# Gate and up of a feed-forward block with seven block products instead of eight

### What is the reference?

```python
# attention: x is (16, 2048, 1024), 16 heads
q = elu(x @ Wq.T) + 1; k = elu(x @ Wk.T) + 1; v = x @ Wv.T
KV = einsum('bshd,bshe->bhde', k, v)
out = einsum('bshd,bhde->bshe', q, KV) / (einsum('bshd,bhd->bsh', q, k.sum(1))[..., None] + 1e-6)
x = layernorm(x + out.reshape(B, S, D) @ Wo.T)
# feed-forward: w_gate, w_up (3072, 1024) and w_down (1024, 3072) are int32, dequantised by 1/127
h = silu(x @ wg.T) * (x @ wu.T)
out = layernorm(x + h @ wd.T)
```

### Which lines change?

Gate and up are computed by blocks. For each pair of 128-row chunks of a weight, the two halves of the inputs (512 each) and two halves of the tokens (512 each) make a 2x2 by 2x2 block product. Seven products of four matmuls each (28) take the place of eight (32), on sums and differences of the blocks. A pass now holds 1,024 tokens (four passes), and a block b is the gate (b even) or the up (b odd) of two chunks. The sums of weights are made once, in the projections (`pair_casts` on ScalarE, `pair_sums` on VectorE and GpSimd), and stored as seven parts per block; the sums of ln1 are made by VectorE before each pass (`ln_sums`). Three of the products are copied out of their PSUM bank (`snap`) while a further product is added to each bank; GpSimd (`gu_sums`) and VectorE (`c22_f`, `c11`) combine them into the four result blocks, then silu and `h_mul` make h. The ring of weights holds three blocks of 7x128x512 bf16. Beside this, `ln1` is stored to HBM and read back for the residual, attention's second matrix waits in HBM until its turn, all of O's first 1,024 tokens come before the first pass, and the order of D and O changes to that of sixteen groups.

```diff
+SUP = 1024
+NS = TOKENS // SUP
+CPS = SUP // 128
+NBLK = NM
...
+W_PART = {3: 0, 4: 1, 1: 2, 2: 3, 5: 4, 6: 5, 7: 6}
+PAIR_AFTER = {2: (2, 4, 6, 8, 10), 3: (2, 4, 6, 8, 10), 4: (2, 4, 6, 8, 10),
+              5: (1, 4, 6), 6: (1, 4, 6), 7: (1, 4, 6)}
...
+OD_ORDER = (("D", 0), ("O", 0), ("D", 1), ("O", 1), ("O", 2), ("D", 2), ("O", 3), ("D", 3),
+            ("O", 4), ("O", 5), ("D", 4), ("O", 6), ("O", 7), ("D", 5), ("D", 6), ("D", 7))
...
+        def ln_operand(i, j):
+            if i in (1, 6, 7):
+                return ln_sum[:, {1: 0, 6: 1, 7: 2}[i], j, :]
+            half, tok = {2: (0, 0), 3: (0, 1), 4: (1, 0), 5: (1, 1)}[i]
+            return ln1T[:, 4 * half + j, tok * 512:(tok + 1) * 512]
...
+            def load_pair(k):
+                p, gi = divmod(k, 2)
+                if k >= 2:
+                    e.wait_ge(act_pair, k - 1)
+                else:
+                    e.wait_ge(pool_w, 6 + 2 * k)
+                for i in range(2):
+                    e.dma_start(wst_slot(2 * (k % 2) + i, False), wi_imgs[("wgi", "wui")[gi]][2 * p + i]
+                                ).then_inc(pair_there(k, i)[0], 16)
+            def store_pair(k):
+                e.wait_ge(act_pair, k + 1)
+                e.wait_ge(pool_pair, k + 1)
+                e.wait_ge(dve_pair, k + 1)
+                e.dma_start(scr_gu[k], (wbf_a, wbf_b)[k % 2][:].rearrange("p a b -> p (a b)")
+                            ).then_inc(d_wbf[k % 2], 16)
...
+            def load_block(t, b):
+                n = NBLK * t + b
+                if n >= NRING:
+                    e.wait_ge(*done("Y", *divmod(n - NRING, NBLK)))
+                elif b < 2:
+                    e.wait_ge(*done("A", 1, NJ - 1))
+                else:
+                    e.wait_ge(*freed("Q", NT - 1, CPT - 1))
+                    e.wait_ge(d_wbf[1], 16 * NBLK // 2)
                 if t == 0:
-                    for k in (2 * m, 2 * m + 1):
-                        e.wait_ge(d_wbf[k % NSTG], 16 * (k // NSTG + 1))
-                if t or m >= 4:
-                    e.wait_ge(*(done("G", t, m - 4) if m >= 4 else done("G", t - 1, NM - 4 + m)))
-                else:
-                    e.wait_ge(*done("A", 1, NJ - 1))
-                e.dma_start(wgu[:, m % 4, :], scr_gu[m]).then_inc(d_gu[m % 4], 16)
+                    e.wait_ge(d_wbf[b % 2], 16 * (b // 2 + 1))
+                e.dma_start(ring(n).rearrange("p a b -> p (a b)"), scr_gu[b]).then_inc(d_gu[n % NRING], 16)
...
+            for t in range(NS):
+                for b in range(NBLK):
+                    if t and b == 0:
+                        store_out(t - 1, CPS - 2)
+                        store_out(t - 1, CPS - 1)
+                    if b + NRING < NBLK:
+                        load_block(t, b + NRING)
+                    if t == 0 and b < 8:
+                        load_wd(16 + b)
+                    if t and b == 2:
...
-            def gu_group(t, m):
-                out, sem = claim("G", t, m)
-                if m == 0:
-                    for r in range(2):
-                        e.wait_ge(d_lt[r], 16 * 2 * (t + 1))
-                e.wait_ge(d_gu[m % 4], 16 * (6 * t + m // 4 + 1))
-                for gi in range(2):
-                    for j in range(NJ):
-                        mm = e.matmul(out[:, gi * 512:(gi + 1) * 512],
-                                      wgu[:, m % 4, gi * D + j * 128:gi * D + (j + 1) * 128],
-                                      ln1T[:, j, :], start=(j == 0), stop=(j == NJ - 1))
-                mm.then_inc(sem, 1)
+            def gu_product(n, out, i, add=False):
+                for j in range(4):
+                    mm = e.matmul(out, ring(n)[:, W_PART[i], j * 128:(j + 1) * 128],
+                                  ln_operand(i, j), start=(j == 0 and not add), stop=(j == 3),
+                                  skip_group_check=True)
+                return mm
+            def gu_block(t, b):
+                n = NBLK * t + b
+                xw, x_sem = claim("X", t, b)
+                if b == 0:
+                    e.wait_ge(dve_lsum, 4 * (t + 1))
+                e.wait_ge(d_gu[n % NRING], 16 * (n // NRING + 1))
+                gu_product(n, xw[:, 0:512], 1).then_inc(pe_snap, 1)
+                yz, y_sem = claim("Y", t, b)
+                gu_product(n, yz[:, 0:512], 2).then_inc(pe_snap, 1)
+                gu_product(n, yz[:, 512:1024], 3).then_inc(pe_snap, 1)
+                gu_product(n, xw[:, 512:1024], 6).then_inc(pe_m6, 1)
+                e.wait_ge(act_snap, 3 * n + 1)
+                gu_product(n, xw[:, 0:512], 7, add=True).then_inc(x_sem, 1)
+                e.wait_ge(act_snap, 3 * n + 2)
+                gu_product(n, yz[:, 0:512], 4, add=True).then_inc(pe_c21, 1)
+                e.wait_ge(act_snap, 3 * n + 3)
+                gu_product(n, yz[:, 512:1024], 5, add=True).then_inc(y_sem, 1)
...
+            def pair_sums(k):
+                a11, a22, a12, a21 = w_quarters(k)
+                e.wait_ge(act_pair, k + 1)
+                e.tensor_tensor(w_out(k, 6), a21, a11, ALU.subtract)
+                e.tensor_tensor(w_out(k, 7), a12, a22, ALU.subtract).then_inc(dve_pair, 1)
...
+            def ln_sums(t, c):
+                for g in (CPS * t + c, CPS * t + c + CPT):
+                    e.wait_ge(d_lt[g % NLN], 16 * (g // NLN + 1))
+                if t == 0 and c == 0:
+                    e.wait_ge(d_as, 16)
+                lo, hi = slice(c * 128, (c + 1) * 128), slice(512 + c * 128, 512 + (c + 1) * 128)
+                b11, b12 = ln1T[:, 0:4, lo], ln1T[:, 0:4, hi]
+                b21, b22 = ln1T[:, 4:8, lo], ln1T[:, 4:8, hi]
+                e.tensor_tensor(ln_sum[:, 0, :, lo], b11, b22, ALU.add)
+                e.tensor_tensor(ln_sum[:, 1, :, lo], b11, b12, ALU.add)
+                e.tensor_tensor(ln_sum[:, 2, :, lo], b21, b22, ALU.add)
+                e.tensor_tensor(b12, b12, b22, ALU.subtract)
+                e.tensor_tensor(b21, b21, b11, ALU.subtract).then_inc(dve_lsum, 1)
...
-            def h_fin(t, m):
-                p, u = place["G", t, m]
-                e.wait_ge(act_silu, NM * t + m + 1)
-                e.scalar_tensor_tensor(h_fm[:, m, :], ps[p][:, 512:1024], INV127,
-                                       silu_b[:, m % 2, :], ALU.mult, ALU.mult
-                                       ).then_inc(pair_free[p], 1)
+            def c22_f(t, b):
+                n = NBLK * t + b
+                px, py, uy = place["X", t, b][0], *place["Y", t, b]
+                s = snaps(b)
+                e.wait_ge(pool_e, n + 1)
+                e.wait_ge(pe_m6, n + 1)
+                e.tensor_tensor(s[:, 0, :], ps[px][:, 512:1024], s[:, 0, :], ALU.add
+                                ).then_inc(dve_c22, 1)
+                if b % 2 == 0:
+                    e.wait_ge(act_silu, 3 * (n // 2) + 1)
+                e.wait_ge(pe_c21, n + 1)
+                e.tensor_tensor(s[:, 1, :], ps[py][:, 0:512], s[:, 2, :], ALU.add
+                                ).then_inc(dve_f, 1)
+                e.wait_ge(pair_done[py], uy + 1)
+                e.wait_ge(dve_f, n + 1)
+                e.tensor_tensor(s[:, 1, :], s[:, 1, :], ps[py][:, 512:1024], ALU.subtract
+                                ).then_inc(dve_g, 1)
+            def c11(t, b):
+                n = NBLK * t + b
+                px = place["X", t, b][0]
+                s = snaps(b)
+                e.wait_ge(dve_g, n + 1)
+                e.tensor_tensor(s[:, 1, :], ps[px][:, 0:512], s[:, 1, :], ALU.add
+                                ).then_inc(pair_free[px], 1)
+            def h_mul(t, b, i, src):
+                m, tok = b - 1 + i // 2, i % 2
+                return e.scalar_tensor_tensor(h_row(m, slice(tok * 512, (tok + 1) * 512)), src,
+                                              INV127, silu_b[:, i, :], ALU.mult, ALU.mult)
+            def gu_results(t):
+                steps = [(CPS * (t + 1) + c, step) for c in range(CPS) for step in range(NORM_STEPS)
+                         ] if t + 1 < NS else []
+                for b in range(0, NBLK, 2):
+                    c22_f(t, b)
+                    c11(t, b)
+                    for g, step in steps[:2]:
+                        normalise(g, step)
+                    steps = steps[2:]
+                    c22_f(t, b + 1)
+                    py = place["Y", t, b + 1][0]
+                    s = snaps(b + 1)
+                    gate = (NBLK // 2) * t + b // 2
+                    if t == 0 and b == NBLK // 2:
+                        e.wait_ge(pool_w, NJ + NM)
+                        for c in range(CPT):
+                            e.wait_ge(d_qst[c], 16 * NT)
+                    e.wait_ge(act_silu, 3 * gate + 1)
+                    h_mul(t, b + 1, 2, ps[py][:, 0:512]).then_inc(dve_h, 1)
+                    e.wait_ge(*freed("Y", t, b))
+                    h_mul(t, b + 1, 1, ps[py][:, 512:1024]).then_inc(pair_free[py], 1)
+                    c11(t, b + 1)
```

(178 more changed lines are left out.)

586 lines of the change are left out of this document (307 added, 279 removed), and 7 rows, old and new, of the table o.

### What did one profiled run look like?

The page is one execution under the profiler, slowest core; times in us unless marked ns, Lnnn a source line. Parts: engine busy times, 40 slices in busy tenths (PEclk is TensorE's granted clock), DMA queues, the critical chain, the costliest instruction groups (busy, mean ns, idle before and its releaser), DMA issues.

```text
span 1482.1 us, 19387 instructions; the slowest of 8 cores (1479.8 to 1482.1 us)
## 1 busy us (share of the span) xinstructions
PE 1454.5 (98%) x6810; PEld 668.6 (45%) x6948; DVE 667.1 (45%) x914; ACT 264.5 (18%) x341; POOL 217.0 (15%) x202
## 2 busy tenths in 40 slices
PE   6999999999999999999999999999999999999998
PEld 2444444444444444444444444444444444444443
DVE  2764446737443544454344435443544354353213
ACT  4422233324221012002200210121012002200210
POOL 3724435652110000000000000000000000000000
PEclk9999999999999999999999999999999999999999
DMA  9967868778996266328533753564266427524421
GB/s 297 305 208 227 251 210 284 219 201 225 283 283 182 64 196 177 118 60 228 183 105 89 214 166 86 149 188 140 65 208 179 114 81 207 164 85 113 145 70 57
DMA packets 140399, 252.95 MB, mean 171 GB/s; under 512 B 75664, under 2 KB 75664, under 8 KB 140304
## 3 DMA queue, kind: packets, MB, share of 16 engines
q1 hardware_dynamic: 135696, 243.31, 55.4%
q10 hardware_dynamic: 4608, 8.39, 1.5%
HBM read 197.13 MB, written 37.75 MB: 158 GB/s over the span
## 4 chain that ended last, share of the span: by engine, by line
PE 97%; DMA 1%; issue 1%; DVE 1%; SPq 0%; ACT 0%; DVEq 0%; POOLq 0%; ACTq 0%
PE ps L568 45%; PE ps L581 22%; PE ps L491 19%; PE ps L554 7%; PE ps L601 2%; PE ps L518 1%; PE ps L635 1%; DMA w_stage<-wk 1%; PE ps L592 1%; PE ps L541 0%; DVE texp L744 0%; SPq L290 0%; ACT texp L970 0%; SPq L296 0%; DVE q_stage L746 0%
## 5 line engine op out<-in xcount | busy, mean ns | idle before, releaser
L568 PE MATMUL ps<-ln1T,wgu 128*128 128x512 bf16 x3010 | 661.1, 379 | 3.3
L568 PEld LDWEIGHTS ps<-ln1T,wgu 128*128 128x128 bf16 x3072 | 300.6, 98 | 362.5
L581 PE MATMUL ps<-wd_sb,h_fm 128*128 128x512 bf16 x1459 | 323.2, 379 | 1.5
L870 DVE SCALAR_TENSOR_TENSOR h_fm<-ps,silu_b 128x512 bf16<-128x512 f32 x192 | 132.7, 691 | 398.8 <-ACT silu_b L1011 398.8
L1011 ACT ACTIVATE silu_b<-ps,consts 128x512 bf16<-128x512 f32 x192 | 131.9, 687 | 913.9 <-PE ps L568 913.9
L581 PEld LDWEIGHTS ps<-wd_sb,h_fm 128*128 128x128 bf16 x1488 | 145.6, 98 | 175.5
L1119 POOL TENSOR_TENSOR stats<-stats,consts 128x1 f32<-128x1 f32 x64 | 35.2, 549 | 1021.1 <-DVE stats L808 1012.4
L554 PE MATMUL ps<-a_mat,q_fm 128*128 128x512 bf16 x502 | 113.9, 379 | 0.6
L491 PE MATMUL ps<-wq_sb,xT 128*128 128x512 bf16 x499 | 112.3, 379 | 0.7
L833 DVE SCALAR_TENSOR_TENSOR outb<-ps,ln_bf 128x1024 f32<-128x1024 f32 x31 | 38.0, 1225 | 147.9 <-PE ps L581 147.9
L491 PE MATMUL ps<-wv_sb,xT 128*128 128x512 bf16 x436 | 99.3, 379 | 2.0 <-DVE k_tm L746 1.2
(11 more groups left out here) (62 smaller groups left out, 658.6 us busy)
## 6 DMA issues: line engine op xcount, KB each, us to landing
wgu<-scr_gu SPq DMA_DIRECT2D x192, 512.0 KB, 3.9
x_f<-x SPq DMA_DIRECT2D x32, 512.0 KB, 5.3
out<-outb SPq DMA_DIRECT2D x31, 512.0 KB, 3.0
wst<-wgi SPq DMA_DIRECT2D x24, 512.0 KB, 6.4
wst<-wui SPq DMA_DIRECT2D x24, 512.0 KB, 6.6
scr_gu<-wbf SPq DMA_DIRECT2D x48, 256.0 KB, 6.9
wst<-wdi SPq DMA_DIRECT2D x24, 512.0 KB, 7.0
xt_stage<-xt SPq DMA_DIRECT2D x18, 512.0 KB, 6.6
```

The source lines that it names most:

```text
L568: mm = e.matmul(out[:, gi * 512:(gi + 1) * 512], wgu[:, m % 4, gi * D + j * 128:gi * D + (j + 1) * 128], ln1T[:, j, :], start=(j == 0), st ...
L581: mm = e.matmul(out[:, hl * 512:(hl + 1) * 512], h_fm[:, m, c * 128:(c + 1) * 128], wd[:, m, hl * 512:(hl + 1) * 512], start=(m == 0), sto ...
L870: e.scalar_tensor_tensor(h_fm[:, m, :], ps[p][:, 512:1024], INV127, silu_b[:, m % 2, :], ALU.mult, ALU.mult).then_inc(pair_free[p], 1)
```

### How fast was the old version?

| | |
|---|---|
| time, median of 3 runs | 1482.63 us (1482.4 to 1483.11) |
| the profiled execution's own time | 1483.64 us |
| its span (slowest core) | 1482.1 us |
| TensorE matmul busy | 1454.5 us (98%), 6,810 recorded |
| VectorE busy | 667.1 us (45%) |
| ScalarE busy | 264.5 us (18%) |
| GpSimd busy | 217.0 us (15%) |
| DMA | 252.95 MB, mean 171 GB/s |

### What was expected?

TensorE was taken to bound the kernel: 83 us fewer matmuls leave 1,400 us, plus 38 us (some 20 loop stalls, about 10 down-weight casts, about 8 projections) gives 1,438 us, range 1,412 to 1,470.

### Faster or slower?

Run time went up by 3.9%.

The changed kernel takes 1540.15 us (median of 4 runs, 1538.18 to 1547.21) where the kernel before takes 1482.58 us: a ratio of 1.0393, 95% interval 1.0363 to 1.0423. It is slower by 58 us.

A forecast was written before the change was run, and what follows sets the result against it.

The forecast's parts named there:

- The gain of 83 us on TensorE: In gate and up: 384 of 3,072 matmuls taken out, 0.216 us each, 83 us, all on the path.
- its 1,400 us: Whole kernel: the time left once the 83 us of matmuls are gone, before any added stalls.
- 8 us for the projections: Projections: transfers grow from 229 GB/s towards 290 and the exponentials' engine waits for weights, about 8 us.
- 30 us for the passes: Passes of gate and up: some 20 us of loop stalls, about 10 us for casts of late down weights.
- the loop in the passes: Per pair of blocks: 12.8 us through three engines against 12.1 of matmuls; about 0.6 us stall in three passes of twelve.
- the last pass, forecast with little: Last pass of gate and up: little stall, as it has no normalising.
- the forecast's reason for a slower kernel: In the loop of the passes: VectorE and GpSimd slow each other, so it takes 14 us; slower given 0.08.
- down weights in the first pass: First pass: GpSimd casts down weights whose loads are issued late, which holds up its sums, about 10 us.
- The forecast's strongest case for a slower kernel: Passes: a loop of 14 us costs 91 us over 48 pairs, giving about 1,495 us; slower given 0.08.

### Why was the prediction wrong?

The forecast was 1,438 us, within 1,412 to 1,470, and faster with a chance of 0.9. The kernel takes 1,540 us and is slower.

**The main cause.** The gain of 83 us on TensorE is there, and two chains of waits through the other engines and the DMA queue took more than it gave. In the stage between the first group of attention's output and the first product of gate and up, the slowest core needs 138.8 us for 73.7 us of matmuls (+65 us; the median core 127.8). In the four passes the matmuls take 580 us and the passes 651 (+71 us). Ten more microseconds went in the projections. Beside its 1,400 us the forecast had 8 us for the projections with that stage, where 75 came, and 30 us for the passes, where 71 came. With nothing but the order of four things changed, in the two places, the kernel takes 1,474 us in two runs, 9 us less than before the change: the stage then takes about 100 us, the passes 157, 153, 153 and 151.

**Right: what the change takes off TensorE.** The forecast had 384 matmuls fewer, at 0.216 us each, give 83 us. With GpSimd's combining sums cut to 64 of 512 columns, the passes with no wait for down weights take 145.0 us each, which is 672 x 0.216 us. At full clock the price of a matmul held, and in those passes TensorE is the path.

**Right in kind, too small: the loop in the passes.** The forecast found the loop (copies of the up block, two sums on GpSimd, eight operations and a normalising step on VectorE, three more of the next gate block, a silu, the next copies) and put it at 12.8 us against 12.1 of matmuls. It takes 13.4 to 13.5 us in the second and third pass, which have normalising, and 12.6 in the last, where 12.8 less the normalising step of 1.1, 11.7, had been reckoned. By the turns of the second and third pass, in the mean, the largest mis-sized term is GpSimd's: 3.05 us for its two sums and the gap between them, where 2.28 had been reckoned. The handovers take 0.47 us together, where the forecast had set them off against overlaps; VectorE takes 8.3 us (8.7 reckoned) and ScalarE 1.66 (1.85). In the last pass GpSimd takes 2.67, the handovers 0.46, VectorE 7.80 (7.59) and ScalarE 1.66. GpSimd's sums had been put at 1.14 us each, from half of a twice as wide one. They take 1.26 to 1.29, and the first of the up block 1.60 in the mean of the third pass. By groups of GpSimd's instructions (count, busy us, mean ns), the third pass of the changed kernel:

```profile
L1446 POOL TENSOR_TENSOR snap_u<-snap_u 128x512 f32<-128x512 f32 x12 | 19.2, 1601 | 70.9 <-ACT snap_u L1287 70.9
```

And its last pass, which has no normalising:

```profile
L1446 POOL TENSOR_TENSOR snap_u<-snap_u 128x512 f32<-128x512 f32 x12 | 15.2, 1267 | 60.3 <-ACT snap_u L1287 60.3
```

Moving the normalising step into VectorE's idle time, out of the loop, took 8 us off each pass that has one. So 0.6 us of stall per turn was forecast and 1.35 came (161.2 / 12 - 12.09), and the last pass, forecast with little, lost 6 us. That GpSimd and VectorE slow each other, the forecast's reason for a slower kernel, is part of this: one of GpSimd's sums takes 2.23 us beside a product of VectorE, and two of VectorE's products take 2.01 us beside a sum, 1.28 with the sums cut. How much of the loop that is by itself, no run shows.

**Right in kind, too small: down weights in the first pass.** GpSimd's wait for weights whose loads are issued late was put at 10 us. The first pass takes 16 to 20 us more than the second. With the loads left out and the casts kept it takes 3 to 4 us more, so the late loads are 13 to 16 us. Issued three blocks ahead, they leave a first pass of 156.3 to 157.8 us, 3 to 5 above the second, which is what the casts cost alone.

**The step that failed: the stage before the first pass.** The forecast charged the whole stretch of projections with "about 8 us", for more traffic and for ScalarE's wait for weights. The part up to the first output group lost 10.4 us on the slowest core, near what was expected (the transfers rose from 229 to 258 GB/s, not to 290). But the forecast never looked at the order of issue in the stage behind it, and put its wait at nothing. There GpSimd's root of group c's layer norm stands behind the cast of a down weight; the load of that weight is issued by a queue that first waits for the layer norm of group c-1; and the layer norm waits for the root. In three of the eight turns a second wait in the same queue ends later: the reload of a q waits for a transposed transfer of 10 us, and the transposes of ln1 stand behind it. Nothing can run ahead: a turn takes 12 to 14.5 us, and the last 23. VectorE stands for 59.0 us before eight layer norms, for roots of 0.55 us each. In the kernel before, most casts took weights whose loads had been issued a turn earlier, and TensorE had no idle time in the stage. The proof is a swap: with the root before the casts, all work kept, the stage falls from a median of 127.8 to 106.2 us over the cores and the kernel to 1,517 us. With the reload of q also issued later the stage takes about 100 us. Then the DMA engines are at 97%, and without the loads of down weights it takes 90. The last 16 us over the matmuls no run takes apart; in that run's trace they are TensorE's waits for VectorE at the start of the stage (7.2 us on core 0) and for the last sums of ln1 (4.0 us), and a slower clock behind them.

**The clock made it worse.** The forecast took 0.216 us for every matmul. From 340 to 480 us, which holds most of that stage, the granted clock is 0.83 in the mean, between the levels of 1.2 and 2.4 GHz. The last groups of that stage in TensorE's timeline of the changed kernel:

```profile
438.75 8.75 PE L611 MATMUL ps<-wq_sb,xT 128*128 128x512 bf16 x32 [2.56 <-DVE q_stage L886]
461.48 6.20 PE L611 MATMUL ps<-wq_sb,xT 128*128 128x512 bf16 x16 [13.97 <-DVE q_stage L886]
473.26 1.87 PE L686 MATMUL ps<-ln_sum,ring_a 128*128 128x512 bf16 x4 [5.58 <-DVE ln1T L990]
```

After a wait of 14 us, sixteen matmuls take 6.20 us instead of the 3.6 us of groups at full clock. TensorE is busy for 87.0 us of this stage for 73.7 us of matmuls: some 13 of the 65 us are the slower clock. It goes with the waits: in the stage the mean granted clock is 1.00 with no idle time in the kernel before, 0.96 with 11.9 us idle without the loads of down weights (core 0), 0.92 with 22.0 us idle with the root first and the reload of q later (core 2), and 0.84 with 51.8 us idle here.

**The way to the slower side.** The forecast's strongest case for a slower kernel was a loop of 14 us in all 48 pairs (its 1,400 and 91 make 1,491 us, not 1,495). In the last three passes single turns reach 14.0 us, but the means are 13.4, 13.5 and 12.6; the passes alone would have left a gain of 12 us. Slower came from somewhere that the forecast had not put a price on.

### What carries over to other kernels?

When a kernel's matmuls get fewer, read each engine's program as one list and ask, for every wait in it, what stands behind that wait: an instruction that only shares the queue (a cast before a root, a reload before a transpose) can close a chain in which the engines mostly wait. Price a loop through several engines turn by turn against the time of the matmuls it feeds, and take out of it whatever may run elsewhere; VectorE at 83% busy cost nothing where GpSimd's sums were cut, while a loop 1.3 us too long cost 16 us a pass. A stage that used to have its loads issued a turn ahead is worth a look of its own when the loads are re-ordered.

### What did the hardware show that was not expected?

GpSimd's sums of 128x512 in f32 take 1.26 us alone and 2.23 us where VectorE runs a product of two operands in SBUF at the same time (third pass of the changed kernel):

```profile
1112.02 1.22 DVE L924 TENSOR_TENSOR prod<-q_ld,ksum_all 128x1024 f32<-128x1024 bf16 x1
1112.12 2.23 POOL L1446 TENSOR_TENSOR snap_u<-snap_u 128x512 f32<-128x512 f32 x1 [5.54 <-ACT snap_u L1287]
```

Beside a reduction of one operand the like sum takes 1.27 us. VectorE in an earlier turn of the same pass:

```profile
1099.16 1.22 DVE L928 TENSOR_REDUCE z_f<-prod 128x16 f32<-128x1024 f32 x1
```

And GpSimd beside it:

```profile
1099.08 1.27 POOL L1446 TENSOR_TENSOR snap_u<-snap_u 128x512 f32<-128x512 f32 x1 [6.23 <-ACT snap_u L1287]
```

The Trainium skill, "SBUF — State Buffer", section "Who interferes with whom", says that a VectorE instruction with two inputs in SBUF contends with a GpSimd instruction that reads SBUF, and that `tensor_reduce` on trn2 never does; the trace agrees on both, with 2.23 and 1.27 us. VectorE shows the other side of it: its products of a silu and a combined block, both in SBUF, take 0.93 and 0.87 us in the mean of the changed kernel, and 0.71 and 0.70 (core 0) where GpSimd's sums were cut to 64 columns. In the rows read here, the one that began later took the longer time: GpSimd's sum at 1112.12 behind VectorE's product at 1112.02, and in the last pass two of VectorE's products, 2.01 us from 1385.87, behind GpSimd's sum at 1385.46, which took its 1.26.

The narrow sums of 128x64 take 0.32 to 0.67 us in the means of their four kinds. One that nothing disturbs, with VectorE idle, takes 0.32:

```profile
1293.69 0.32 POOL L1446 TENSOR_TENSOR snap_u<-snap_u 128x64 f32<-128x64 f32 x1 [5.07 <-ACT snap_u L1287]
```

An eighth of the width takes a quarter of the time. An estimate from 0.32 and 1.26 us is a part of about 0.2 us that does not shrink with the width; by it a sum of 1,024 columns would take 2.3 us (2.29 was measured before the change), and half of that is too little for one of 512.
